# The shared expert as a dense stage over pairs, and expert tiles that copy resident weights on chip

## The edit

A new stage computes the shared expert densely for each pair: transposed normalized rows are stored per pair by phase 1 (`xn2T_store`) and loaded back, TensorE multiplies 374 columns by `sw1` (four matmuls), ScalarE applies gelu, TensorE multiplies by `sw2` (twelve matmuls), VectorE adds the result to the residual rows loaded back into `base`, and the sum is stored over them in `row_store`. TensorE issues the up products of six pairs and the down products of five between the steps of phase 1's tail; the rest follows after phase 1.

All of `w1` and `w3` is loaded once during that stage into `wide`, memory that phase 1 used for `qx` and one `prob` buffer. In phase 2 ScalarE copies a tile's `w1` and VectorE its `w3` from there into one of two slots. The shared products, the gelu and the weight loads are gone from the tiles. The down product has two banks instead of one. The first four tiles gather twice: normalized rows from a store of their own (`xn2_store`), before the sums are stored, and the sums afterwards.

```diff
+SHARED_UP = ((PAIRS, 0), (PAIRS, 4), (PAIRS, 6), (PAIRS, 8), (PAIRS, 11), (PAIRS + 1, 2))
+SHARED_DOWN = ((PAIRS, 4), (PAIRS, 7), (PAIRS, 9), (PAIRS + 1, 1), (PAIRS + 1, 5))
+ADDED = ((PAIRS, 5), (PAIRS, 8), (PAIRS + 1, 0), (PAIRS + 1, 3))
+        wide = sb("wide", [128, 2 * E * INNER])
+        w1_sb, w3_sb = wide[:, 0:E * INNER], wide[:, E * INNER:2 * E * INNER]
...
+            for k in range(PAIRS):
+                if 2 <= k < PAIRS - XS:
+                    load_xs(k + XS)
+                if k < 2 * E:
+                    w_sb, w_up = (w1_sb, w1) if k % 2 == 0 else (w3_sb, w3)
+                    part = slice(k // 2 * INNER, k // 2 * INNER + INNER)
+                    sp.dma_start(w_sb[:, part], w_up[:, part]).then_inc(s["up_weights"], 16)
+                if 2 <= k < PAIRS - 1:
+                    load_base(k + 1)
...
+            for t in range(BANKED):
+                gp.wait_ge(ids_in[t], 16)
+                gather_first(t, xn2_store, slice(0, D), got_in[t])
+            for par in range(2):
+                gp.wait_ge(base_out[par], PAIRS // 2 * 64)
+            for t in range(BANKED):
+                gp.wait_ge(s["x_tr"], t + 1)
+                gather_first(t, row_store, slice(0, 2 * D), base_got[t])
             tiles(gp, scatter)
...
+            for k in range(PAIRS):
+                if k >= 2:
+                    act.wait_ge(s["ysh_mm"], k - 1)
+                for c in range(NC):
+                    act.wait_ge(s["sh_mm"], k * NC + c + 1)
+                    act.activation(shared_of(k, c), sh_ps[c][:, 0:FRAMES], ACT.Gelu).then_inc(s["gelu_ok"], 1)
+                if 1 <= k < PAIRS - 1:
+                    store_base(act, k - 1)
...
+                    w = act.value_load(tab_w[0:1, bass.ds(t, 1)], min_val=0, max_val=(E - 1) * INNER)
+                    wait(act, s["up_mm"], (t - SLOTS) * 2 + 2)
+                    act.activation(up_w[n % SLOTS][:, 0, :], w1_sb[:, bass.ds(w, INNER)], ACT.Copy)\
...
             def step2(t, n, turn):
+                up_copy(t + 2, n + 2)
                 activate(t + 1, n + 1)
-                activate_shared(t + 1, n + 1)
                 xgT_copy(t + 2, n)
...
+            def add_shared(k):
+                y = ysh_ps[k % 2]
+                dve.wait_ge(base_in[k % 2], (k // 2 + 1) * 64)
+                dve.wait_ge(s["ysh_mm"], k + 1)
+                dve.tensor_tensor(base[k % 2][:, 0:2, :], base[k % 2][:, 0:2, :],
+                                  y[:, 0:256].rearrange("p (t n) -> p t n", t=2), ALU.add)
...
+                    w = dve.value_load(tab_w[0:1, bass.ds(t, 1)], min_val=0, max_val=(E - 1) * INNER)
+                    wait(dve, s["up_mm"], (t - SLOTS) * 2 + 2)
+                    dve.tensor_copy(up_w[n % SLOTS][:, 1, :], w3_sb[:, bass.ds(w, INNER)]).then_inc(s["w3_ok"], 1)
...
             def step2(t, n, turn):
+                up_copy(t + 2, n + 2)
                 hidden(t + 1, n + 1)
                 wait(dve, s["down_mm"], t + 1)
-                dve.tensor_tensor(res[n % 2][:, :], got[n % BANKED][:, D:2 * D], y_ps[:, 0:D], ALU.add)\
+                dve.tensor_tensor(res[n % 2][:, :], got[n % BANKED][:, D:2 * D], y_ps[n % 2][:, 0:D], ALU.add)\
...
+            def shared_up(k):
+                pe.wait_ge(xs_in[k % XS], (k // XS + 1) * 16)
+                for c in range(NC):
+                    if k > 0:
+                        pe.wait_ge(s["gelu_ok"], (k - 1) * NC + c + 1)
+                    pe.matmul(sh_ps[c][:, 0:FRAMES], sw1_sb[:, c * 128:c * 128 + 128], xs[k % XS],
+                              start=True, stop=True).then_inc(s["sh_mm"], 1)
...
+            for k in range(len(SHARED_UP), PAIRS):
+                shared_up(k)
+                if k < PAIRS - 1:
+                    shared_down(k - 1)
...
             def step2(t, n, turn):
-                w = expert(t)
-                up(t + 1, n + 1, turn)
-                up_shared(t + 1, n + 1)
+                up(t + 1, n + 1)
+                w = pe.value_load(tab_w[0:1, bass.ds(t, 1)], min_val=0, max_val=(E - 1) * INNER)
                 rows_T(t + 2, n + 2, turn)
-                wait(pe, s["gelu_ok"], t + 1)
-                wait(pe, s["res_ok"], t)
-                for c in range(NC):
-                    pe.matmul(y_ps[:, 0:D], shared[n % 2][:, c * 128:c * 128 + 128],
-                              sw2_sb[:, c * 128:c * 128 + 128], start=(c == 0), stop=False)
+                wait(pe, s["res_ok"], t - 1)
                 wait(pe, s["hid_ok"], t + 1)
```

More of the change, by code:

```diff
@@ L144, in tower @@
         gate_sb = sb("gate_sb", [128, E])
-        up_w = [sb(f"up_w{i}", [128, 2, INNER]) for i in range(STAGED)]
+        wide = sb("wide", [128, 2 * E * INNER])
+        up_w = [sb(f"up_w{i}", [128, 2, INNER]) for i in range(SLOTS)]
         w2_sb = sb("w2_sb", [128, E * INNER])
@@ L174, in tower @@
         xnT = [sb(f"xnT{i}", [128, COLS]) for i in range(2)]
-        qx = [sb(f"qx{i}", [128, HEADS // 2, 2, COLS]) for i in range(2)]
+        QX = HEADS * COLS
+        qx = [wide[:, i * QX:i * QX + QX].rearrange("p (h b n) -> p h b n", h=HEADS // 2, b=2) for i in range(2)]
         xv = [sb(f"xv{i}", [128, 2, HEADS, VW]) for i in range(2)]
@@ L179, in tower @@
         neg_max = sb("neg_max", [128, 4, 2])
-        prob = [sb(f"prob{i}", [128, 3, COLS]) for i in range(2)]
+        prob = [wide[:, 2 * QX:2 * QX + 3 * COLS].rearrange("p (r n) -> p r n", r=3),
+                sb("prob1", [128, 3, COLS])]
+        w1_sb, w3_sb = wide[:, 0:E * INNER], wide[:, E * INNER:2 * E * INNER]
         pT0 = sb("pT0", [128, HEADS, 2, HALF])
@@ L230, in tower @@
         res = [h_raw[:, i, :] for i in range(2)]
-        half_tanh, gate_u, *double = (
-            m[:, :, :].rearrange("p a n -> p (a n)")[:, 0:INNER] for m in (*sq, *xl[0:2]))
-        hidT, shared = double[0:2], double[2:4]
+        half_tanh, gate_u, *hidT = (
+            m[:, :, :].rearrange("p a n -> p (a n)")[:, 0:INNER] for m in sq)
+        xs = [m[:, h, :] for m in (xin, x_sq) for h in range(2)]
+        base = [m[:, :, :].rearrange("p a n -> p (a n)")[:, 0:COLS].rearrange("p (t n) -> p t n", t=RT)
+                for m in (z[LAYERS], z_sum)]
         bank = [ctx.enter_context(nc.psum_tensor(f"bank{i}", [128, 512], F32)) for i in range(4)]
@@ L241, in tower, with shared_of, store_base, token_pieces @@
         up_ps = (pT0_ps, pT1_ps, score_ps[:, 0:512], score_ps[:, 512:1024])
-        sh_ps, y_ps = pv_ps, d_ps
+        y_ps = (d_ps, b_ps)
+        sh_ps = (score_ps[:, 0:512], score_ps[:, 512:1024], mix_ps, b_ps)
+        ysh_ps = (pT0_ps, pT1_ps)
+        def shared_of(k, c):
+            return xl[2 * (k % 2) + c // 2][:, c % 2, :]
+        def store_base(eng, k):
+            eng.wait_ge(s["base_ok"], k + 1)
+            for t, lo, hi, at in token_pieces():
+                eng.dma_start(row_store[k * COLS + at:k * COLS + at + hi - lo, D:2 * D], base[k % 2][lo:hi, t, :])\
+                   .then_inc(base_out[k % 2], 16)
+        def token_pieces():
+            return ((0, 0, 128, 0), (1, 0, M1, 128), (1, M1, 128, HALF), (2, 0, FRAMES - 256, HALF + 128 - M1))
         def mix_bank(a, u):
@@ L285, in tower @@
             "table_step", "table_ok",
-            "up_mm", "sh_mm", "x_tr", "xgT_ok", "tanh_ok", "gelu_ok", "gate_ok", "hid_ok",
+            "xn2_stored", "xn2T_stored", "up_weights", "sh_mm", "gelu_ok", "ysh_mm", "base_ok", "w1_ok", "w3_ok",
+            "up_mm", "x_tr", "xgT_ok", "tanh_ok", "gate_ok", "hid_ok",
             "down_mm", "res_ok")}
         ids_in = [sem(f"ids_in{i}") for i in range(LISTED)]
-        up_in = [sem(f"up_in{i}") for i in range(STAGED)]
+        xs_in = [sem(f"xs_in{i}") for i in range(XS)]
+        base_in = [sem(f"base_in{i}") for i in range(2)]
+        base_out = [sem(f"base_out{i}") for i in range(2)]
         got_in = [sem(f"got_in{i}") for i in range(BANKED)]
+        base_got = [sem(f"base_got{i}") for i in range(BANKED)]
         stored = [sem(f"stored{i}") for i in range(2)]
@@ L308, in _, with load_xs, load_ids, load_base @@
             sp.dma_start(lists.rearrange("(p n) a -> p (n a)", p=128), no_rows[:, :]).then_inc(s["lists_cleared"], 16)
+            def load_xs(k):
+                if k >= XS:
+                    sp.wait_ge(s["sh_mm"], (k - XS) * NC + NC)
+                sp.wait_ge(s["xn2T_stored"], (k + 1) * 16)
+                sp.dma_start(xs[k % XS], xn2T_store[k * 128:k * 128 + 128, :]).then_inc(xs_in[k % XS], 16)
+            def load_ids(t, n, turn):
+                wait(sp, stored[n % 2], ((turn - 1) * (LISTED // 2) + n // 2 + 1) * 16)
+                place_t = sp.value_load(tab_row[0:1, bass.ds(t, 1)], min_val=0, max_val=(E + 1) * CAP_TILES - 1)
+                sp.dma_start(tile_ids[n][:, :], lists[bass.ds(place_t * 128, 128), :]).then_inc(ids_in[n], 16)
+            def load_base(k):
+                if k >= 2:
+                    sp.wait_ge(base_out[k % 2], k // 2 * 64)
+                sp.wait_ge(s["rows_stored"], (k + 1) * 80)
```

(150 more changed lines are left out.)

25 lines of the change are left out of this document (13 added, 12 removed).

## The computation

```python
h = h + attn(layernorm(h))
xf = layernorm(h)
idx = top_1(xf @ gate_w.T)                      # one of 8 experts; its weight is softmax of one value, 1
y = w2[idx] @ (silu(w1[idx] @ xf) * (w3[idx] @ xf))
y = y + gelu(xf @ sw1.T) @ sw2.T                # the shared expert: 128 -> 512 -> 128
out = h + y
```

## Where the time went without the edit

| | |
|---|---|
| time, median of three runs | 1634.65 us (1633.9 to 1634.71) |
| the profiled execution: its own time, and its span in the trace | 1635.0 us, 1633.3 us |
| mean granted TensorE clock of that execution | 0.985 |
| busy share of the span: PE, DVE, ACT, POOL | 96%, 60%, 53%, 55% |
| PE, DVE, ACT, POOL busy in the 200 us from 1400 to 1600 (phase 2) | 200.0, 72.5, 59.2, 89.0 us |
| PE busy in the 30 us from 1125 to 1155 (between the phases) | 2.94 us, granted clock 0.50 |
| DMA engines' busy share, data rate in 1400 to 1600 | 0.51, 155 GB/s |
| one gate product L833, one residual addition L846 (DVE), mean | 688 ns, 288 ns |
| one tanh L573, one gelu L579 (ACT), mean | 597 ns, 597 ns |

### One profiled run, no edit

The page is one execution under the profiler, slowest core; times in us unless marked ns, Lnnn a source line. Parts: engine busy times, 40 slices in busy tenths (PEclk is TensorE's granted clock), DMA queues, the critical chain, the costliest instruction groups (busy, mean ns, idle before and its releaser), DMA issues.

```text
span 1633.3 us, 40824 instructions
## 1 busy us (share of the span) xinstructions
PE 1567.6 (96%) x12077; PEld 1340.0 (82%) x12078; DVE 985.5 (60%) x2782; ACT 857.8 (53%) x2002; POOL 895.4 (55%) x1086
## 2 busy tenths in 40 slices
PE   6999999999999999999999999994699999999997
PEld 2787887877878778887788878883699999999997
DVE  2567777777777777777777777786233333333332
ACT  4566666666666666666666666642223322233331
POOL 6555666656666566665666656633244444444442
PEclk9999999999999999999999999997799999999999
DMA  3001000010010000001000010000455555555541
GB/s 131 11 20 30 20 21 25 23 28 19 19 26 22 28 19 19 25 23 28 19 19 24 23 28 20 11 21 20 138 158 160 159 159 157 157 155 157 156 149 50
DMA packets 75191, 101.21 MB, mean 62 GB/s; under 512 B 27365, under 2 KB 39786, under 8 KB 75008
## 3 DMA queue, kind: packets, MB, share of 16 engines
q1 hardware_dynamic: 63408, 81.78, 17.0%
q0 software_dynamic: 11152, 18.46, 3.7%
q10 hardware_dynamic: 576, 0.27, 0.1%
HBM read 82.24 MB, written 19.68 MB: 62 GB/s over the span
## 4 chain that ended last, share of the span: by engine, by line
PE 93%; DVE 2%; DMA 1%; POOL 1%; issue 1%; ACT 0%; SPq 0%; POOLq 0%; DVEq 0%; ACTq 0%
PE side_ps L869 21%; PE score_ps L930 14%; PE side_ps L899 7%; PE bank L1071 6%; PE score_ps L1071 6%; PE bank L1092 6%; PE bank L1080 6%; PE bank L1096 6%; PE bank L949 5%; PE side_ps L901 3%; PE bank L962 3%; PE bank L950 2%; PE bank L966 2%; PE bank L874 2%; PE side_ps L874 1%; PE side_ps L909 1%
## 5 line engine op out<-in xcount | busy, mean ns | idle before, releaser
L406 POOL TENSOR_TENSOR sq<-xl 128x374 f32<-128x374 f32 x256 | 206.4, 810 | 231.4 <-ACT xl L508 228.2
L543 ACT ACTIVATE prob<-score_ps,neg_max 128x187 f32<-128x187 f32 x756 | 272.5, 414 | 65.5 <-DVE neg_max L734 62.9
L930 PE MATMUL score_ps<-xnT,qx 128*128 128x187 f32 x1512 | 304.5, 324 | 0.0
L734 DVE TENSOR_REDUCE neg_max<-score_ps 128x2 f32<-128x374 f32 x378 | 206.5, 546 | 156.6 <-PE score_ps L930 149.3
L930 PEld LDWEIGHTS score_ps<-xnT,qx 128*128 128x128 f32 x1512 | 245.9, 190 | 38.6 <-issue 0.6
L474 POOL DMA_INDIRECT z<-row_store,tile_ids x101 | 103.6, 1026 | 232.8 <-DVE h_raw L846 215.3
L869 PE MATMUL side_ps<-sq,w_out_c 128*128 128x374 f32 x496 | 206.2, 497 | 5.9 <-POOL sq L406 5.1
L446 POOL TENSOR_TENSOR z_sum<-z_sum,z 128x374 f32<-128x374 f32 x192 | 185.4, 979 | 42.4 <-ACT z L508 41.3
L662 DVE COPY qx<-side_ps 128x384 f32<-128x384 f32 x256 | 142.5, 556 | 106.2 <-PE side_ps L901 95.9
L508 ACT ACTIVATE xl<-side_ps,b_in_sb 128x374 f32<-128x374 f32 x248 | 142.1, 573 | 118.6 <-PE side_ps L869 113.7
L508 ACT ACTIVATE z<-side_ps,b_out_sb 128x374 f32<-128x374 f32 x248 | 142.5, 574 | 96.4 <-PE side_ps L869 93.0
(11 more groups left out here) (149 smaller groups left out, 3205.8 us busy)
## 6 DMA issues: line engine op xcount, KB each, us to landing
up_w<-in_w SPq DMA_DIRECT2D x202, 256.0 KB
xin<-in_xT SPq DMA_DIRECT2D x32, 374.0 KB, 3.0
row_store<-rows SPq DMA_DIRECT2D x64, 128.0 KB
w_sb<-in_w SPq DMA_DIRECT2D x1, 2048.0 KB, 9.7
row_store<-rows SPq DMA_DIRECT2D x32, 64.0 KB
row_store<-rows SPq DMA_DIRECT2D x32, 59.0 KB
tile_ids<-lists SPq DMA_DIRECT2D x101, 0.5 KB
z<-row_store,tile_ids POOLq DMA_INDIRECT x101, 2.8
```

The costliest lines, as they stand in the source:

```text
L406: gp.tensor_tensor(sq[i][:, h, :], xl[i][:, h, :], xl[i][:, h, :], ALU.mult).then_inc(s["squared"], 1)
L543: e = act.activation(prob[hp % 2][:, row, half * SECOND:half * SECOND + TOK], scores_in(c, n)[:, t, :], ACT.Exp, bias=neg_max[:, n % 4, t: ...
L734: dve.tensor_reduce(neg_max[:, n % 4, :], scores_in(c, n), AX.X, ALU.max, negate=True)\
L930: v = pe.matmul(out[:, t, :], q, xnT[p][:, half * SECOND:half * SECOND + TOK], start=True, stop=True)
```

## A guess before measuring

TensorE was taken to bound both the tile stage and the stretch between the phases. 1634.65 - 11 (shared expert) - 25 (waits) + 14 (tile loops) + 3 (stage fill) gave about 1616, 1612 us with less low clock; range 1594 to 1642 us.

## Timing with the edit

New time over old: 1.0798, so slower.

The kernel with the change took 1764.76 us (median of four runs, 1763.11 to 1767.07) against 1634.68 us before: a ratio of 1.0798, interval 1.0784 to 1.0811, about 130 us slower. The profiled execution took 1767.07 us, with a span of 1765.3 us and a mean granted clock of 0.957 (0.985 before).

The account below looks back on a forecast made before the run.

Parts of the forecast that it names:

- 5.3 us a pair, 170 us in all, that alone saves 11 us: Dense shared expert: TensorE needs 5.3 us a pair, 170 over 32 pairs, against 181 us removed from 101 tiles.
- of the 30 us of waits I expect 25 to go: Between the phases: list-free dense work fills TensorE's 30 us of waits for routing, lists and gathers; 25 us saved.
- three loops of one length don't fit without loss: Tile stage: TensorE 2.79, GpSimd about 2.7, VectorE near 2.8 us; so 2.93 us a tile, 14 us over the stage.
- The rival that had the kernel end above 1634 us: Tile stage: GpSimd's gap or VectorE's copy makes tiles 3.25 us, stage 46 us over, kernel 1644 us; slower has 0.14.

## Looking back

### Why the prediction was wrong

The forecast was 1612 us (1594 to 1642), 23 us less than before; the kernel took 1764.76 us, 130 more. There are two causes of about the same size, and neither was in the forecast. Pieces of rows that the sixteen DMA engines didn't share evenly cost the dense stage 65 to 69 us, and two waits added to VectorE's loop in phase 1 cost 56 to 61 us.

**The step "5.3 us a pair, 170 us in all, that alone saves 11 us" took TensorE's work for the stage's pace.** This was the forecast for the shared expert as a dense stage over 32 pairs. The work was sized well: with the pieces recut, the added waits moved to GpSimd and six buffers for the residual rows instead of two, a pair takes 5.17 us when nothing holds TensorE. But each pair also loads 374 residual rows of 512 bytes and stores them back, and the sum had no term for that. In the changed kernel a buffer came back only after 15.28 us for two pairs, 7.64 a pair. The cause is the row counts 59, 69 and 118 of the pieces: cut into 48 + 11, 64 + 5 and 112 + 6 rows, with the same rows and bytes, the otherwise unchanged kernel fell from 1764.76 to 1700.13 us (1.0798 to 1.0375 times the kernel before), and from the first up product to the last the stage took 189.9 us instead of 258.2. It wasn't the two buffers: with six and the old pieces, the kernel stayed at 1.0811 times. With six buffers and the waits moved, SyncE no longer waited for a buffer, and a pair still took 7.78 us on average.

The Trainium skill (DMA: Bandwidth & Descriptors, "Why a DMA increments its semaphore by 16 and not by 1") says how many engines a transfer gets: the largest number up to 16 that divides the outermost dimension on both sides, and, for transfers issued as these are from SyncE and ScalarE, the lowest-numbered ones. By it 59 rows go to one engine, 69 to three and 118 to two, so the first engine gets 8 + 59 + 23 + 59 = 149 of 374 packets. The 240 us from 1210 to 1450 of the changed kernel show 11,088 packets on ScalarE's store queue at 7.7% of sixteen engines, 27 ns each; so by that page the first engine needs an estimated 4.0 us for a pair's load and 4.0 us for its store, 8 us together. The trace agrees: a pair took 7.6 to 7.8 us, and for stretches all engines together moved 20 to 23 GB/s, about what one does at 27 ns a packet. The packet counts fit the rule too: ScalarE's queue carried 22 packets a pair beyond the 374 rows, and 86 with the recut pieces, and these are the sums of the engines that the rule gives the pieces (16 + 1 + 3 + 2, and 16 + 16 + 11 + 16 + 5 + 16 + 6). Which engine carried which packet the profile doesn't show.

**The step "of the 30 us of waits I expect 25 to go" failed with it.** The forecast let the dense pairs run while the last routing, lists and gathers finish. The routing chain no longer holds TensorE, but the dense pairs that were to fill its time made TensorE wait for their own loads, by way of the stores that ScalarE issues ahead of gelu: 12.50 and 11.48 us at first, and the low clock after each wait came back too (granted 0.78 from 1210 to 1300 us).

**Phase 1 wasn't in the sum at all.** The forecast has no term for the six new stores per pair and the two waits on them, so it took them as free. The stores nearly are: with the waits moved to GpSimd, phase 1's last mixer product came at 1069.03 us, where it was 1067.38 before the change and 1131.05 with it. The waits on VectorE aren't. VectorE's loop of two pairs went from 252 to 256 instructions, instruction loads went from 4 to 56 between 250 and 1085 us, and VectorE stood still for about 5 us each of the eleven times that the loop of twelve turns started over. The same number of waits on counts reached long ago, put into the kernel before without any store, took it from 1639.56 to 1696.38 us; the waits moved to GpSimd, with all stores kept, took the changed kernel to 1.0423 times the kernel before, from 1.0798. The Trainium skill (Runtime: NRT & Kernel Launch, "Instruction fetch mechanics") says that on most engines instructions come in blocks of 256 through a window of two blocks, and that a taken branch to a block outside it must wait for a fetch. The trace agrees that a fetch per turn is what the loop pays, with 56 loads against 4; why four instructions tip it, where 256 would still fit two blocks, isn't settled, since the trace doesn't show where the block borders lie.

**The tile stage was forecast well.** The forecast was 2.93 us a tile, 0.14 more than TensorE's work of 2.79, because three loops of one length don't fit without loss: 296 us. Measured were 2.88 us a tile on average once the stage ran, with many tiles at 2.79, and 302 us from the first up product to the last. 101 tiles of 2.88 us are 291 us; the rest went mostly in the first tiles, where TensorE waited for gathers of the stored sums and for weight copies. The loss that the forecast named is there; which of the three loops sets it isn't shown. The rival that had the kernel end above 1634 us put the loss here, with 3.25 us a tile; that didn't happen.

With both faults removed and six buffers the kernel takes 0.9915 times the kernel before, 14 us less; the forecast had 23. Each fix alone brings the kernel back by one of the two costs, and the two together make up the whole loss; the 14 us came only with all three edits, and what the six buffers add is not shown. So the reasoning about TensorE's work was right in kind, and it was lost to two costs that its sum had no term for.

### What to carry to other kernels

Before a stage that moves rows is costed by its arithmetic, look at the row count of every transfer: pieces of 59, 69 and 118 rows, whose largest divisors up to 16 are 1, 3 and 2, left most DMA engines idle here, and what was issued behind them waited. A mean DMA share of 29% doesn't rule that out. The share in slices of a quarter microsecond shows it, and so does an issue time that grows from 0.4 to 3 us for the same transfer. A loop whose instruction count grows, even by waits that never wait, can fall into fetching its code at every turn, as this one did between 252 and 256 instructions: look for idle time released by "issue" that comes once per turn, and for packets on the instruction queue.

### What was not expected of the hardware

A four-instruction difference in a loop cost 57 us, 5.2 us for each of the eleven times that the loop started over, while the engine's own work was unchanged. Issuing a transfer isn't a fixed cost: the load of 187 KB took 3.10 us to issue behind backed-up pieces and 0.36 us when they were cut evenly. And the tiles came 2.88 us apart on average, only 0.09 more than TensorE's work, although GpSimd's gather and scatter with their gaps take 2.79 us too.
